# A transformer chain on eight cores: TensorE without 23 of its 55 idle products

### What does this kernel compute?

```python
x = block0(x)   # self-attention, cross-attention over 77 tokens, GELU MLP
x = block1(x)   # window attention, top-16 cross-attention, SwiGLU MLP
x = block2(x)   # rotary attention with a mask, cross-attention, GELU-tanh MLP
x = block3(x)   # prototype attention, router, three experts, gate
# each part of a block:
h = layernorm(x) * (1 + scale) + shift     # scale and shift from the condition vector
o = softmax(q @ k.T / sqrt(8)) @ v         # or an MLP
x = x + gate * (o @ w_out + b_out)
```

### Which lines change?

The table of idle products keeps the 14 at the start, the 2 of the first phase's columns and the 16 inside the top-16 search. The other 23 are gone: 4 ahead of the transposes of XN (phases 3, 4, 6, 7), 10 behind the transposes (2, 3, 3, 1, 1 in phases 0, 1, 2, 5, 8), 4 ahead of the scores (1, 2, 1 in phases 1, 4, 6), 4 behind the scores (2 each in phases 4 and 6), and 1 behind the turn of the row sums in phase 6. No other instruction is touched.

```diff
-IDLE = {"start": 14,
-        "cols": 2,
-        "norm": {3: 1, 4: 1, 6: 1, 7: 1},
-        "modulate": {0: 2, 1: 3, 2: 3, 7: 0},
-        "maxima": {ROPE: 2, TOP: 2},
-        "scores": {1: 1, 4: 2, 6: 1}}
+IDLE = {"start": 14, "cols": 2}
...
                 setup(p)
-                idle_bank = BQ if p in QK_AT else IDLE_BANK
-                if p:
-                    idle(IDLE["norm"].get(p, 0), idle_bank)
-                elif kind in NORMED:
+                if p == 0:
                     idle(IDLE["cols"])
...
                     elif p in ROWS_AT and p > 0:
                         gate_products(p)
-                    elif p != PROTO_AT:
-                        idle(IDLE["modulate"].get(p, 1), idle_bank)
...
                         pe.wait_ge(qk_ready, qk_products(p))
-                    idle(IDLE["scores"].get(p, 0), 3)
...
                         open_y(p)
-                    idle(IDLE["maxima"].get(kind, 0), BQ)
...
                             turn_rsum(p)
-                            idle(1, 3)
                         elif p == 7:
```

### Where does the old version spend its time?

The page is one execution under the profiler, slowest core; times in us unless marked ns, Lnnn a source line. Parts: engine busy times, 40 slices in busy tenths (PEclk is TensorE's granted clock), DMA queues, the critical chain, the costliest instruction groups (busy, mean ns, idle before and its releaser), DMA issues.

```text
span 110.0 us, 2166 instructions; the slowest of 8 cores (109.1 to 110.0 us)
## 1 busy us (share of the span) xinstructions
PE 93.8 (85%) x747; PEld 63.6 (58%) x747; DVE 72.6 (66%) x289; ACT 60.2 (55%) x188; POOL 37.7 (34%) x67
## 2 busy tenths in 40 slices
PE   6999788879899888999765899799689988996980
PEld 2365366357674546747533598364457656795970
DVE  6626984659353586489999658466974885553372
ACT  5604971177565795134467365655951393655760
POOL 8700796025201039503697040210994050201000
PEclk9999999999999999999999999999999999999999
DMA  4895999998300000000000000000000000000000
GB/s 88 161 261 158 305 333 329 369 310 296 140 0 6 0 0 0 0 6 0 0 3 3 0 0 0 6 0 0 0 0 6 0 3 0 0 0 0 6 0 27
DMA packets 2174, 7.74 MB, mean 70 GB/s; under 512 B 753, under 2 KB 1521, under 8 KB 1777
## 3 DMA queue, kind: packets, MB, share of 16 engines
q1 hardware_dynamic: 2016, 7.52, 22.2%
q10 hardware_dynamic: 146, 0.07, 0.2%
HBM read 7.53 MB, written 0.07 MB: 69 GB/s over the span
## 4 chain that ended last, share of the span: by engine, by line
PE 47%; ACT 18%; issue 13%; DVE 10%; POOL 9%; POOLq 1%; DVEq 0%; ACTq 0%
ACT E L722 9%; PE PS L852 8%; PE PS L1160 5%; ACT EC L722 5%; PE PS L1055 3%; POOL rstd L541 3%; PE PS L1135 3%; POOL taken L588 3%; PE PS L1195 3%; POOL EC L592 2%; PE PS L1212 2%; PE PS L1220 2%; PE PS L982 2%; PE PS L1204 2%; ACT HE L777 2%
## 5 line engine op out<-in xcount | busy, mean ns | idle before, releaser
L852 PE MATMUL PS<-zero_b 128*128 128x512 bf16 x55 | 18.3, 429 | 0.9 <-POOL zero_b L530 0.9
L541 POOL TENSOR_TENSOR rstd<-mean_var,minus_half 128x1 f32<-128x1 f32 x10 | 5.6, 563 | 26.1 <-DVE mean_var L1459 26.1
L722 ACT ACTIVATE E<-PS,MX 128x128 f32<-128x128 f32 (+1 forms) x44 | 11.4, 378 | 4.2 <-DVE MX L1602 3.1
L599 POOL TENSOR_TENSOR HS<-E 128x256 f32<-128x256 f32 (+1 forms) x9 | 5.7, 637 | 15.0 <-ACT E L722 15.0
L666 ACT ACT_TABLE_LOAD x8 | 10.3, 1283 | 0.1
L852 PEld LDWEIGHTS PS<-zero_b 128*128 128x128 bf16 x55 | 6.4, 125 | 6.0 <-issue 4.4
L1608 DVE TENSOR_REDUCE MX<-PS 128x4 f32<-128x308 f32 (+2 forms) x18 | 8.7, 531 | 1.7 <-PE PS L1055 0.7
L722 ACT ACTIVATE EC<-PS,MX 128x77 f32<-128x77 f32 x28 | 6.4, 367 | 4.8 <-DVE MX L1608 4.8
L671 ACT ACTIVATE X<-PS 128x128 f32<-128x128 f32 x9 | 2.5, 278 | 11.2 <-DVE stats L1457 11.2
L1465 DVE TENSOR_SCALAR XN<-X,mean_var,rstd 128x128 f32<-128x128 f32 x10 | 3.8, 384 | 7.1 <-POOL rstd L541 7.1
L1657 DVE COPY PT<-PS 128x512 f32<-128x512 f32 (+2 forms) x9 | 5.8, 653 | 1.8 <-PE PS L1116 1.7
(11 more groups left out here) (253 smaller groups left out, 238.9 us busy)
## 6 DMA issues: line engine op xcount, KB each, us to landing
W<-in_w SPq DMA_DIRECT2D x1, 2052.5 KB, 22.8
W<-in_w SPq DMA_DIRECT2D x1, 1920.0 KB, 13.1
W<-in_w SPq DMA_DIRECT2D x1, 1600.0 KB, 17.2
W<-in_w SPq DMA_DIRECT2D x1, 832.0 KB, 7.5
W<-in_w SPq DMA_DIRECT2D x1, 256.0 KB, 5.7
W<-in_w SPq DMA_DIRECT2D x1, 192.0 KB, 4.1
W<-in_w SPq DMA_DIRECT2D x1, 128.0 KB, 3.5
TABLES<-in_tables SPq DMA_DIRECT2D x1, 128.0 KB, 13.0
```

The lines of the kernel that those rows point to most:

```text
L541: pool.tensor_tensor(rstd[:, :], mean_var[:, 1:2], minus_half[:, :], ALU.pow).then_inc(rstd_done.sem, 1)
L599: pool.tensor_tensor(HS[:, c, :, 0:m], exps_of(p, c, 0, m), exps_of(p, c, m, 2 * m), ALU.add).then_inc(half_sum.sem, 1)
L722: ins = act.activation(dst[:, j, :], scores_at(p, c, j, j + 1), ACT.Exp, bias=MX[:, c, j:j + 1])
L852: pe.matmul(bank(at, 0, 512), zero_b[:, :].broadcast_to([P, P]), zero_b[:, :].broadcast_to([P, 512]), start=True, stop=True)
```

### What were the times without the change?

| what | value |
|---|---|
| median of 3 runs (lowest, highest) | 112.31 us (112.31, 112.41) |
| the profiled execution | 111.75 us, span 110.0 us on its slowest core |
| spans of the 8 cores | 109.1 to 110.0 us |
| TensorE busy | 93.8 us, 85% of the span, 747 products |
| idle products (line 852) | 55 products, 18.3 us busy, mean 429 ns |
| VectorE, ScalarE, GpSimd busy | 72.6, 60.2, 37.7 us |
| chain that ended last, by engine | PE 47%, ACT 18%, issue 13%, DVE 10%, POOL 9% |
| line 852 on that chain | 8% |

### What did the forecast say?

The prediction took the kernel as bound by latency, one 128x128 matrix going from engine to engine with TensorE taking its list in order. Its sum was 112.31 - 1.3 + 3.3 = 114.3 us, range 110.7 to 118.5 us.

### What happened to the run time?

The kernel now needs 3.5% more time.

The changed kernel takes 116.27 us (median; 115.55 to 117.08), the kernel before 112.31 us on the same chip: 1.035 times as long, 95% interval 1.0265 to 1.0436. It is 3.96 us slower, although TensorE issues 23 products less.

A forecast was written before the change was run, and what follows sets the result against it.

The forecast's parts named there:

- The rival: Whole kernel: real products alone keep the clock at its upper level, only removed delays count, 111.0 us; chance of faster 0.36.
- That the clock would fall at the start of phase 1: Around phase 1's start: without idle products little is streamed, so the clock falls there or in a like stretch, at least once.
- The 1.3 us that the removed delays should give back: Phase 1 (about 0.25 us), at 30.77 us (0.15 to 0.2), five places in phases 4 to 8 (about 0.2 each): 1.3 us off.
- The +3.3 us of one fall: One attention phase at the lower clock: doubles the scores' 0.84 us and some 2.5 us of projection, transposes and values, +3.3 us.

### Why was the prediction right in direction, and where it failed?

**The main cause.** The kernel is slower because TensorE's clock falls from 2.4 to 1.2 GHz in phase 1 on all eight cores of the profiled execution, which costs a core 0.9 to 1.1 us where it stays low for 3.4 us and 2.5 us where it stays low for 6.8 us (10.76 us before and 13.23 us after, from phase 0's output to phase 1's), and on most cores again in phase 7 (10.48 to 11.61 us). With the four idle products of phase 1 put back alone the kernel took 112.37 us, 1.0012 of the kernel before, and no core fell in either phase. With all 23 products in their places but one column each in place of 512, it took 116.96 us. So the products held the clock by what their 512 columns make TensorE do, and not by their place in its list, and nearly all of the loss starts in phase 1. The rival, that the real products alone keep the clock up and the kernel gets faster, is refuted by the fall on all eight cores.

**That the clock would fall at the start of phase 1: right.** The stretch ahead of the fall is thin, that is, TensorE has little to stream in it. From 18.75 to 21.57 us the slowest core runs four products of one column, one transpose, one projection and the masks. It is not still: TensorE's longest wait in this stretch is the 0.56 us ahead of the transpose. From 20 to 22 us it is busy 1.40 us of 2.00; with the idle products it had been 2.00 us. The Trainium skill, in "TensorE: Matmul & The Clock Gate", section "What's actually happening", has a clock with these two levels that follows how busy TensorE has been lately. The trace agrees on the levels, with granted clocks of 1.00 and 0.50 and mixtures of them, but that section's table sets the lower level beside an idle engine; here the measurement decides, and the clock fell on an engine whose longest wait in that stretch was 0.56 us.

**The 1.3 us that the removed delays should give back: wrong.** This step took an idle product's end in the chain as the time at which TensorE came free, at seven places of about 0.2 us (as listed they add up to 1.4 us). On a core that fell only in phase 1, the way from phase 1's output projection to phase 7's took 64.68 us, against 64.69 us before: nothing came back. With thirteen of the products left out and the clock kept up in phases 1 and 7, the kernel took 112.36 us, where this step would have some 0.7 us less than before. The reason in phase 1 can be read off the slowest cores: from the start of the transpose to the start of QT it takes 1.24 us before (19.75 to 20.99 us) and 1.24 us after (19.91 to 21.15 us). The projection record began at 20.57 us before, 0.16 us behind HT's end at 20.41 us, of which its weight load (from 20.46 us) is part; the idle record that seemed to hold it up to 20.73 us runs to its modelled end and overlaps it by 0.16 us. A piece in the chain need not be a delay.

**The +3.3 us of one fall: near the total by luck.** One fall over an attention phase was to double the scores' 0.84 us and some 2.5 us more. The long fall of the slowest core cost 2.47 us and began just behind the scores, which stayed at 0.84 us; a short one cost about 1 us. (On core 7, where the fall began earlier, the scores took 1.28 us in place of 0.80 us.) The loss is near 3.3 us only because the slowest core fell twice: 0.17 + 2.47 - 0.05 + 1.13 - 0.01 = 3.71 us between the profiled cores, where the forecast was -1.3 + 3.3 = 2.0 us. That, and the 1.3 us that did not come back, is why 116.27 us lies above the forecast 114.3 us, inside its range of 110.7 to 118.5 us.

**The second fall: not priced.** The forecast had a fall in phase 1 "or in a like stretch, at least once", and the price of one. On six of eight cores a second fall came, in phase 7, and cost 1.1 to 1.3 us. It needs no fall before it: with the six idle products of phases 6 and 7 taken out of the kernel before and the whole program started 1 us later, two cores fell in phase 7 without having fallen before and took 11.77 us for it, the others 10.47 us. With the same late start and all products in place none fell. So those six products hold the clock there. Why phase 7 did not fall when phase 1 alone was mended stays open. That phase 1's loss had moved phase 7 in time fits the late start, but time from the program's start does not decide it: cores that reached phase 7 between 82.78 and 82.95 us fell in the one kernel and not in the other, and the two differ in thirteen further products as well. On the cores that fell there, after the change and after the late start, the fall began 2.7 to 3.5 us behind the start of phase 6's output projection (worked out from the granted clock of 1 us stretches). A thin stretch is a hazard, then, and not a certain fall: it struck six of eight cores after the change and two of eight after the late start.

### What carries over to other kernels?

Work that looks idle can be what pays for the engine's clock: after taking it out, look first at the granted clock of every core. Idle products that stood on the chain cost nothing here, because the product behind them (in phase 1) waited for its operand and its weight load anyway, so test the gain on a stretch with an unchanged clock before counting pieces of the chain as savings. Where one fall shifts the work behind it, mend the first one and measure again: here 4 products of 23 brought the median back to within 0.2% of the kernel before. They do not make the later stretches safe: one of ten executions took 116.93 us, and phase 7 fell on two cores at a later start even with 17 of the 23 in place.

### What did the runs show of the hardware that was not expected?

The granted clock of the trace can miss the lower level at the start. In the kernel before the first 14 idle products took 5.48 us, which is 391 ns from start to start, and the first 16 have a median of 634 ns; later on three of them take 0.65 us, 215 ns each. Yet the column shows the upper level from the first microsecond on (stretches as above):

```profile
2.00:3.00 1.00, 1.00 (x4) 0.31 (x3) 0.91 (x2) 0.65 (x2) 1.00 (x3) 1.00 1.31 245
```

What the lower level makes of such a product is seen in a kernel that has thirteen of the 23 left out, on core 3, in a stretch of the top-16 search whose granted clock is 0.50 to 0.57 (the first of the five starts ahead of the fall):

```profile
L852 PE MATMUL PS<-zero_b x5: 382/631/631, 56.8 to 60.6; 128*128 128x512 bf16 x5
```

So at the start the length and the spacing of the products are to be believed.

What a fall of 3.4 us costs depends on the stretch: 0.9 to 1.1 us in phase 1, 1.1 to 1.3 us in phase 7. In the top-16 search, where the chain of the kernel before runs through GpSimd, core 0 of the changed kernel was low for 3.4 us (57 to 61 us) and took 18.78 us from phase 3's output to phase 4's, against 18.60 us before: 0.2 us, and up to 0.5 us in the kernels with some products put back. But a fall can last much longer. With the ten products of phases 1, 6 and 7 put back and the other thirteen out, core 3 of the profiled execution was low from 57.4 to 71.1 us (mean clock 0.940), and its outputs of phases 3, 4 and 6 started at 44.41, 64.86 and 87.06 us, 4.2 us more than before for the two stretches together. That execution took 116.36 us, the other nine 112.21 to 112.54 us. One of nineteen executions of the kernel before took 116.09 us as well, so one in ten does not show that the missing products make long executions more frequent. Falls in the search do come with their absence: six of eight cores had one in this trace, none in that of the kernel before. Whether the five idle products of phase 4, which were out there, prevent that was not tried; nor which of the four of phase 1 are needed.
